# Routing the last feed-forward layer of a four-layer transformer by expert, on one core

## The chip, the core and the metric

The kernel runs on one core of one Trainium2 chip. A core has four compute engines that the profile names PE (TensorE, the matrix unit, whose weight loads stand in rows of their own as PEld), DVE (VectorE), ACT (ScalarE) and POOL (GpSimd), and SP (SyncE), which here issues transfers and waits. They run side by side and meet in semaphores; data moves between the core's memory and DRAM over 16 DMA engines. The metric is the device time of one execution, in microseconds (us), as the median of several runs.

## What is computed

`x` is 1024 tokens by 128 columns (4 sequences of 256), float32. Eight blocks follow each other, four attentions on a small context and four mixtures of experts, each `x = x + block(layernorm(x))`. The one that changes is the last:

```python
logits = x @ Wr                                   # 8 choices per token
probs = softmax(logits)
p, ind = the largest of probs and its index
out = 2 * p * swiglu(x, expert[ind])              # nothing is added where ind is 7
out = out + swiglu(x, shared)                     # every token
# swiglu(x, Wu, Wg, Wd) = ((x @ Wu) * silu(x @ Wg)) @ Wd, 128 -> 512 -> 128
```

So there are seven routed experts and one shared one; of the eight products that could be formed for a token, at most two enter the result.

## The kernel before, in words

The program is written engine by engine: each function adds to the instruction streams of PE, ACT, DVE, POOL and SP, each stream runs in its own order, and every order and every wait is written out by hand. `program` (L1597 to L1764) calls the blocks in turn. `load_constants` (L107) starts the first loads; `context` (L236) prepares keys and values from the context, with the first work of POOL, DVE and PE; each `normalize` (L183) computes the layer norm of `x_res` (`k.X`) on DVE and POOL, transposes it on PE (L223) and copies the transpose to `xT` on ACT (L230).

`ffn3` (L1521) is the last block. It computes all eight experts for all 1024 tokens. The tokens are two halves of 512. A loop over four pairs of experts forms, for each expert and half, the up and the gate product: four chunks of 128 hidden columns, each chunk two products of 128 by 512. `split_product` (L657, its matmul on L661) forms a product in three passes over operands split in a high and a low part (`wh`/`wfl` for the weights, split by POOL on L688 and L690; `xTh`/`xTl` for the input, on L675 and L681), so a chunk is six matmuls. ACT applies Silu to the gate (L1571), DVE multiplies it with up (L1580). `down_product` (L723, its matmul on L727) multiplies the 512 hidden columns with the down weights in plain float32: 16 products of 128 by 128 for a half, and the trace shows two MATMUL instructions for each. DVE adds the result to `x_res`, scaled by the token's weight for this expert (L738). The order of units on PE is written out by hand:

```python
            up(0, 0)
            up(0, 1)
            down(0, 0)
            up(1, 0)
            down(0, 1)
            up(1, 1)
            down(1, 0)
            down(1, 1)
```

PE's only other work there is the router: eight small products of logits (L591) ahead of the loop; DVE turns them into the choice and the weights (L610 to L647), after it has formed the low parts of the input (L681).

The weights of two experts are in memory at a time; SP loads the next ones when the down products that read the old have ended (`load_experts`, L786, its transfers on L796 and L800). SP waits for the result at the end, and one transfer of 512 KB stores it (L1762).

Three streams matter for what the change moves. POOL runs `load_constants`, `context`, `normalize` and the weight splits in program order. SP runs the loads in program order, and L121 waits until the constants have landed. DVE runs the router's steps and then the multiplications of the loop.

## Time and profile before

| | us |
|---|---|
| three runs, median (lowest to highest) | 1411.57 (1409.82 to 1412.72) |
| the profiled execution, span of its records | 1411.0 |
| PE busy in the span | 1132.7 |
| DVE, ACT, POOL busy in the span | 736.7, 510.2, 217.4 |

The profile gives a span and no second time beside it. The page adds up each engine's busy time; the chain of waits follows the work that ended last back to the start; the timeline lists instructions in order with the idle time before them; the groups add up the instructions of one line; the windows give busy time and the granted clock of PE for stretches of the span (1.00 is 2.4 GHz, 0.50 is 1.2 GHz). All times in rows are from the start of the span.

### The profile page before, as it was taken

What the parts mean: (1) busy time and instruction counts of PE and PEld (TensorE: products, weight loads), DVE (VectorE), ACT (ScalarE), POOL (GpSimd) and SP (SyncE); (2) the same over time, 40 slices, a digit from 0 to 9 for tenths busy, and PEclk for the clock granted to TensorE, in tenths of its full rate; (3) what the DMA queues carried; (4) which work ended last, traced back from release to release, by engine and by line L of the source; (5) the groups of instructions that cost most, each with busy time, mean ns of one, the idle gap of its engine ahead of it and who ended that gap; (6) DMA issues with size and microseconds to landing.
All of it is one profiled execution on the core that took longest, in us unless ns stands there. A gap on an engine that the chain in (4) does not pass through costs nothing.

```text
span 1411.0 us, 21310 instructions
## 1 busy us (share of the span) xinstructions
PE 1132.7 (80%) x6436; PEld 863.4 (61%) x6436; DVE 736.7 (52%) x3068; ACT 510.2 (36%) x1160; POOL 217.4 (15%) x202
## 2 busy tenths in 40 slices
PE   2332633799888889988998889788998988689998
PEld 1121422699755559975655555676787777368887
DVE  3798987311355551135564846676347552544443
ACT  1213312244255554335564646233233132223221
POOL 2423221011000101110000200122212120201110
PEclk8556665799899989999999999799999999679999
DMA  4000000011000010130000000001110001001110
GB/s 172 1 1 1 0 1 1 1 45 45 30 0 0 0 60 31 45 134 1 1 0 0 0 0 0 1 1 45 46 60 0 15 15 43 3 0 46 45 45 15
DMA packets 9338, 33.43 MB, mean 24 GB/s; under 512 B 1082, under 2 KB 3522, under 8 KB 8258
## 3 DMA queue, kind: packets, MB, share of 16 engines
q1 hardware_dynamic: 8400, 28.71, 5.7%
q10 hardware_dynamic: 882, 4.11, 0.8%
q8 instruction: 19, 0.31, 0.1%
q14 instruction: 37, 0.30, 0.1%
HBM read 32.29 MB, written 0.52 MB: 23 GB/s over the span
## 4 chain that ended last, share of the span: by engine, by line
PE 64%; DVE 9%; ACT 4%; issue 4%; POOL 2%; DVEq 0%; ACTq 0%; POOLq 0%
PE ps L661 23%; PE ps L727 16%; PE ps L978 4%; PE ps L944 3%; ACT a_probs L1028 2%; PE ps L963 2%; PE ps L927 2%; DVE f_z L1421 2%; PE ps L1001 2%; PE ps L915 2%; PE ps L919 1%; DVE stat L1410 1%; POOL r L179 1%; PE ps L965 1%; PE ps L1356 1%
## 5 line engine op out<-in xcount | busy, mean ns | idle before, releaser
L727 PEld LDWEIGHTS ps<-wf_sb,f_h 128*128 128x128 f32 x2048 | 236.4, 193 | 3.5
L727 PE MATMUL ps<-wf_sb,f_h 128*128 128x128 f32 x2048 | 236.8, 276 | 0.0
L738 DVE SCALAR_TENSOR_TENSOR x_res<-ps,r_comb,x_res 128x128 f32<-128x128 f32 x256 | 72.2, 345 | 292.9 <-PE ps L727 292.7
L661 PE MATMUL ps<-f_xT_low,f_w_high 128*128 128x512 f32 x320 | 136.4, 426 | 2.8 <-ACT f_h L1381 1.3
L661 PE MATMUL ps<-xhat_r,wf_sb_r 128*128 128x512 f32 x320 | 129.3, 404 | 0.0
L661 PE MATMUL ps<-xhat_r,f_w_high 128*128 128x512 f32 x320 | 128.9, 403 | 0.0
L1028 ACT ACTIVATE a_probs<-ps,a_negmax 128x320 f32<-128x320 f32 x192 | 98.8, 526 | 80.6 <-DVE a_negmax L1073 80.6
L1073 DVE TENSOR_REDUCE a_negmax<-ps 128x1 f32<-128x320 f32 x192 | 80.8, 484 | 38.6 <-PE ps L950 31.1
L407 PE MATMUL ps<-consts_sb,a_prob 128*128 128x128 f32 x64 | 14.9, 409 | 96.2 <-POOL a_prob L570 77.7
L978 PE MATMUL ps<-a_probsT,a_v 128*64 128x256 f32 (+1 forms) x576 | 80.9, 399 | 4.6 <-ACT a_oT L1033 4.6
L661 PEld LDWEIGHTS ps<-f_xT_low,f_w_high 128*128 128x128 f32 x320 | 62.3, 195 | 27.2 <-DVE f_h L1580 12.8
L963 PE MATMUL ps<-consts_sb,a_probs 128*128 128x128 f32 x384 | 69.1, 282 | 12.0 <-ACT a_probsT L1043 6.8
L688 POOL CAST f_w_high<-wf_sb 128x512 fp32r<-128x512 f32 (+1 forms) x32 | 23.6, 738 | 356.0 <-DMA wf_sb<-wf_dram 355.9
L1381 ACT ACTIVATE f_h<-ps,vecs_sb 128x512 f32<-128x512 f32 x64 | 43.1, 691 | 96.3 <-PE ps L661 95.7
L1571 ACT ACTIVATE f_z<-ps 128x512 f32<-128x512 f32 x64 | 38.4, 599 | 102.9 <-PE ps L661 100.5
L520 DVE MATCH_REPLACE8 a_w<-a_top,a_w 128x64 f32<-128x64 f32 x384 | 75.0, 220 | 0.1
L944 PE MATMUL ps<-a_k,a_q 64*128 64x320 f32 x384 | 66.8, 459 | 8.6 <-DVE a_k L1062 4.3
L407 PEld LDWEIGHTS ps<-consts_sb,a_prob 128*128 128x128 f32 x64 | 11.8, 213 | 99.8 <-POOL a_prob L570 80.6
L661 PEld LDWEIGHTS ps<-xhat_r,f_w_high 128*128 128x128 f32 x320 | 62.0, 194 | 15.6
L1580 DVE TENSOR_TENSOR f_h<-ps,f_z 128x512 f32<-128x512 f32 x64 | 44.3, 692 | 50.6 <-ACT f_z L1571 50.2
L661 PEld LDWEIGHTS ps<-xhat_r,wf_sb_r 128*128 128x128 f32 x320 | 62.4, 195 | 10.9
L1083 DVE TENSOR_SCALAR a_probs<-a_probs,a_sums 128x320 f32<-128x320 f32 x192 | 66.2, 408 | 1.7
(220 smaller groups left out, 2084.5 us busy)
## 6 DMA issues: line engine op xcount, KB each, us to landing
wf_sb<-wf_dram SPq DMA_DIRECT2D x24, 512.0 KB, 3.5
wf_sb<-wf_dram SPq DMA_DIRECT2D x8, 768.0 KB, 4.1
ws_sb<-ws_dram SPq DMA_DIRECT2D x4, 1024.0 KB, 5.5
wa_sb<-wa_dram ACTq DMA_DIRECT2D x1, 2048.0 KB, 8.2
ws_sb<-ws_dram SPq DMA_DIRECT2D x4, 512.0 KB, 6.1
wa_sb<-wa_dram SPq DMA_DIRECT2D x1, 1280.0 KB, 5.6
consts_sb<-consts_dram ACTq DMA_DIRECT2D x1, 1102.0 KB
rows_sb<-rows_dram SPq DMA_DIRECT2D x1, 1024.0 KB, 9.3
```

The lines of the kernel that those rows point to most:

```text
L520: nc.vector.match_replace(k.w[:, tt, h, :], top[:, h, :], src[:, tt, h, :], imm_value=NEG).then_inc(s_top, 1)
L661: mm = nc.tensor.matmul(out, w, x, start=(n == 0), stop=(n == len(passes) - 1))
L727: mm = k.nc.tensor.matmul(k.ps[:, 4 + half, tt * P:(tt + 1) * P], h[:, half, f, tt * P:(tt + 1) * P], w(f), start=(f == 0), stop=(f == FC ...
L738: k.nc.vector.scalar_tensor_tensor(k.X[:, t, :], k.ps[:, 4 + half, tt * P:(tt + 1) * P], k.comb[:, t, bass.ds(e, 1)], k.X[:, t, :], ALU.mu ...
L944: mm = nc.tensor.matmul(k.ps[:, m, 0:KEYS], k.aq[64 * hh:64 * hh + 64, j, qt * P:(qt + 1) * P], k.ak[64 * hh:64 * hh + 64, j, :], start=Tr ...
L963: nc.tensor.transpose(k.ps[:, 4 + hh, c * S + qt * P:c * S + (qt + 1) * P], prob[:, c * P:(c + 1) * P], const(k, "ident"))
L978: mm = nc.tensor.matmul(k.ps[64 * hh:64 * hh + 64, 7, 0:S], k.av[0:rows_, c, h * 64:(h + 1) * 64], k.apt[0:rows_, j % 2, hh, c, :], start= ...
L1028: nc.scalar.activation(k.ap[:, slot, :], k.ps[:, m, 0:KEYS], ACT.Exp, bias=k.anm[:, slot:slot + 1], scale=1.0, accum_out=k.asm[:, slot:slo ...
L1073: v.tensor_reduce(k.anm[:, slot:slot + 1], k.ps[:, m, 0:KEYS], AX, ALU.max, negate=True)\
L1083: v.tensor_scalar(k.ap[:, slot, :], k.ap[:, slot, :], k.asm[:, slot:slot + 1], None, ALU.mult).then_inc(s_pn, 1)
L1381: m = a(k.h[:, half, f, :], src, ACT.Gelu, bias=v("up_b", 4 * FC, e * FC + f), scale=1.0)
L1580: nc.vector.tensor_tensor(k.h[:, ju % 2, f, :], k.ps[:, 2 * (f % 2), :], k.gate[:, f % 2, :], ALU.mult).then_inc(s_h, 1)
```

## The change

The last feed-forward block is written anew. The shared expert is still computed for all tokens in split products, as eight chunks and two down products, and added to `x_res`. The routed part is computed only for the chosen expert:

- The router's choice becomes a 0/1 matrix in bfloat16. `ranks` on PE counts, by 16 small products with a triangular and a full matrix of ones, how many tokens of the same expert stand ahead of each token and how many each expert has. DVE turns this into a slot for each token (`pos`), so that the tokens of an expert lie together and each expert begins a new tile of 128 slots; 14 tiles (`SLOTS3`) hold every case. The expert of each tile (`eid`) is computed too.
- POOL writes the normalized rows, with two columns more (the weight, and the token's number), to a DRAM scratch by eight indirect DMAs of 128 rows. SP reads the scratch back in four transfers of up to four tiles.
- For each of the 14 tiles PE reads the tile's expert from memory into a register (`value_load`) and addresses the weights with it. It forms gate and up as two float32 products with the rows as the stationary operand and 512 weight columns moving, transposes the product back in four transposes, and multiplies with the down weights in four products of 128 by 128. ACT does Silu and scales the tile's result by the weight (`y_out`), DVE the multiplication and the copy of the transpose. SP stores the results in slot order to a second scratch, in four transfers.
- When all are stored, POOL reads them back in token order by eight indirect DMAs; DVE adds them to `x_res` in two halves, and each half is stored by a transfer of its own.
- The weights of all eight experts are loaded ahead into one tile `w3` (`expert_weights3`), shared first, when the third feed-forward block has ended. POOL splits only the shared expert's.
- At the start, SP also fills the first scratch from an input of zeros (998 KB) and a part of the second; the constants grow by 224 columns (112 KB); POOL fills two 128 by 128 matrices, and waits for the constants for one of them before its work in `context`.
- Semaphores that were one per layer are shared by layers with a base count (`csem`, `base`); this touches the waits of the other feed-forward blocks and of `attention12` in their counts alone.

The core of the diff (left out are ACT's and DVE's per-tile waits, which follow the pattern of PE's, the middle of DVE's slot computation, and the bookkeeping of semaphores):

```diff
-                  ("cos1", N), ("sin1", N), ("cosq3", S), ("sinq3", S), ("cosk3", N), ("sink3", N)):
+                  ("cos1", N), ("sin1", N), ("cosq3", S), ("sinq3", S), ("cosk3", N), ("sink3", N),
+                  ("before", P), ("tiles", E), ("below", E * E), ("starts", 16), ("token", T)):
...
+SLOTS3 = (T * P + (E - 1) * (P - 1)) // P
+WIDE = D + 2
...
-    engine.wait_ge(sem, count + CREDIT)
+    engine.wait_ge(sem, count + base(sem))
...
         sp.dma_start(k.rowv[:, NROW_FIRST:NROW], d["rows"][NROW_FIRST:NROW].partition_broadcast(P)).then_inc(k.s_rows, 16)
+        sp.dma_start(k.xs_dram[:, :], d["empty"]).then_inc(k.s_empty, 16)
+        sp.dma_start(k.y_dram[SLOTS3 * P:, :], d["empty"][0:P, 0:D]).then_inc(k.s_empty, 16)
...
+        pool.memset(k.all16[:, :], 1.0).then_inc(k.s_ranks, 1)
+        pool.wait_ge(k.s_const, CONSTS_LOADED)
+        nc = k.nc
+        nc.gpsimd.tensor_copy(k.before16[:, :], const(k, "before")).then_inc(k.s_ranks, 1)
...
+    xh = k.xh if wide is None else wide[:, :, 0:D]
...
+def expert_weights3(k, before):
+
+    s_w, s_split = {"shared": k.sem("f3_shared_loaded"), "routed": k.sem("f3_routed_loaded")}, k.sem("f3_shared_split")
+
+    @k.block.sync
+    def _(sp):
+        before(sp)
+        sp.dma_start(k.w3[:, E - 1, :], k.d["wf3"][E - 1, :, :]).then_inc(s_w["shared"], 16)
+        for e in range(E - 1):
+            sp.dma_start(k.w3[:, e, :], k.d["wf3"][e, :, :]).then_inc(s_w["routed"], 16)
+
+    @k.block.gpsimd
+    def _(pool):
+        w = k.w3[:, E - 1, 0:2 * F]
+        pool.wait_ge(s_w["shared"], 16)
+        k.nc.gpsimd.tensor_copy(k.ws2l[:, 0:2 * F], w).then_inc(s_split, 1)
+        pool.wait_ge(s_split, 1)
+        k.nc.gpsimd.tensor_tensor(k.ws2l[:, 2 * F:4 * F], w, k.ws2l[:, 0:2 * F].bitcast(F32), ALU.subtract).then_inc(s_split, 1)
+    return s_w, s_split
+
+def ffn3(k, s_xT, first):
...
     @k.block.tensor
     def _(pe):
+        for t in range(T):
+            s_xT(pe, t // TB)
+            mm = nc.tensor.matmul(k.ps[:, ROUTE, t * E:(t + 1) * E], k.xT[:, t * P:(t + 1) * P], k.wr[:, 3, :],
+                                  start=True, stop=True)
+        mm.then_inc(s_lg, 1)
...
+        def shared_up(half, f):
+            n = 4 * half + f
+            if f == 0:
+                pe.wait_ge(s_lo, b_lo + half + 1)
+            if n == 0:
+                pe.wait_ge(s_split, 2)
+            if n >= 2:
+                pe.wait_ge(s_h, n - 1)
...
+        def ranks():
+            pe.wait_ge(k.s_ranks, 2)
+            pe.wait_ge(s_oh, 1)
+            out = lambda a, n: k.ps[:, ROUTE, a:a + n]
+            oh = lambda a, b: k.oh16[:, a:b, :]
+            nc.tensor.matmul(out(T * E, T * E), k.before16[:, :], oh(0, T), start=True, stop=False)
+            for s in range(1, T):
+                nc.tensor.matmul(out(T * E + s * E, (T - s) * E), k.all16[:, :], oh(0, T - s), start=False, stop=(s == T - 1))
+            for t in range(T):
+                mm = nc.tensor.matmul(out(2 * T * E, E), k.all16[:, :], oh(t, t + 1), start=(t == 0), stop=(t == T - 1))
+            mm.then_inc(s_rank, 1)
+
+        shared_up(0, 0)
+        shared_up(0, 1)
+        ranks()
+        shared_up(0, 2)
+        shared_up(0, 3)
+        shared_up(1, 0)
+        shared_down(0)
+        shared_up(1, 1)
+        shared_up(1, 2)
+        shared_up(1, 3)
+        shared_down(1)
+
+        def rows_T(c):
+            a, b = chunks[c]
+            pe.wait_ge(s_xs[c], 16)
+            if c == 1:
+                pe.wait_ge(s_eid, 1)
+            if c >= 2:
+                pe.wait_ge(s_acc, c - 1)
+            for s in range(a, b):
+                mm = nc.tensor.transpose(k.ps[:, TBANK[c], (s - a) * P:(s - a + 1) * P], k.xs[:, s, 0:D], ident)
+            mm.then_inc(s_tr, 1)
+
+        expert = {}
+
+        def up(s):
+            pe.wait_ge(s_xsT, s // 4 + 1)
+            if s == 0:
+                pe.wait_ge(s_eid, 1)
+                pe.wait_ge(s_w["routed"], 16 * (E - 1))
+                pe.wait_ge(s_h, 8)
+            if s >= 2:
+                pe.wait_ge(s_eh, s - 1)
+            expert[s] = pe.value_load(k.eid[0:1, s:s + 1], min_val=0, max_val=E - 1)
+            w = k.w3[:, bass.ds(expert[s], 1), :].rearrange("p o n -> p (o n)")
+            x = k.xsT[:, s * P:(s + 1) * P]
+            for g in (1, 0):
+                nc.tensor.matmul(k.ps[:, 2 * (s % 2) + g, :], x, w[:, g * F:(g + 1) * F], start=True, stop=True).then_inc(s_u, 1)
+
+        def turn(s):
+            pe.wait_ge(s_eh, s + 1)
+            if s < 2:
+                pe.wait_ge(s_xsT, s + 1)
+                if s == 1:
+                    pe.wait_ge(s_rows, 16 * T)
+            else:
+                pe.wait_ge(s_te, s - 1)
+            for f in range(FC):
+                mm = nc.tensor.transpose(k.ps[:, 6 + s % 2, f * P:(f + 1) * P], k.eh[:, s % 2, f * P:(f + 1) * P], ident)
+            mm.then_inc(s_t, 1)
+
+        def down(s):
+            pe.wait_ge(s_te, s + 1)
+            if s < 2:
+                pe.wait_ge(s_xsT, s + 3)
+            else:
+                pe.wait_ge(s_y, s - 1)
+            w = k.w3[:, bass.ds(expert[s], 1), 2 * F:3 * F].rearrange("p o n -> p (o n)")
+            for f in range(FC):
+                mm = nc.tensor.matmul(k.ps[:, 4 + s % 2, 0:D], k.ehT[:, s % 2, f * P:(f + 1) * P], w[:, f * P:(f + 1) * P],
+                                      start=(f == 0), stop=(f == FC - 1))
+            mm.then_inc(s_d, 1)
+
+        rows_T(0)
+        rows_T(1)
+        up(0)
+        rows_T(2)
+        rows_T(3)
+        up(1)
+        turn(0)
+        for s in range(2, SLOTS3):
+            up(s)
+            turn(s - 1)
+            down(s - 2)
+        turn(SLOTS3 - 1)
+        down(SLOTS3 - 2)
+        down(SLOTS3 - 1)
...
+        def y_out(s):
+            act.wait_ge(s_d, s + 1)
+            nc.scalar.activation(k.ey[:, s, :], k.ps[:, 4 + s % 2, 0:D], ACT.Identity, scale=k.xs[:, s, D:D + 1],
+                                 bias=0.0).then_inc(s_y, 1)
...
+        for half in range(2):
+            dve.wait_ge(s_hi, b_hi + half + 1)
+            cols = slice(half * 512, (half + 1) * 512)
+            v.tensor_tensor(xl[:, cols], k.xT[:, cols], xh[:, cols].bitcast(F32), ALU.subtract).then_inc(s_lo, 1)
...
+        dve.wait_ge(s_rank, 1)
+        rank = k.ps[:, ROUTE, T * E:2 * T * E].rearrange("p (t e) -> p t e", e=E)
+        count = k.ps[:, ROUTE, 2 * T * E:2 * T * E + E]
+        st.add(v.tensor_tensor(k.over[:, :, :], count.unsqueeze(2).to_broadcast([P, E, E]),
+                               const(k, "tiles").unsqueeze(1).to_broadcast([P, E, E]), ALU.is_gt))
+        st.wait()
...
+        v.tensor_copy(k.pos[:, :], k.posf[:, :]).then_inc(s_pos, 1)
+        v.tensor_copy(k.eid[:, 0:SLOTS3], k.eidf[:, :]).then_inc(s_eid, 1)
...
+        for n in range(5):
+            shared_h(n)
+        shared_sum(0)
+        for n in range(5, 8):
+            shared_h(n)
+        shared_sum(1)
...
+        for half in range(2):
+            dve.wait_ge(s_back[half], 16 * HALF)
+            dve.wait_ge(s_acc, 2)
+            x = k.X[:, HALF * half:HALF * (half + 1), :]
+            v.tensor_tensor(x, x, k.er[:, HALF * half:HALF * (half + 1), :], ALU.add).then_inc(s_sum, 1)
...
+    @k.block.gpsimd
+    def _(pool):
+        pool.wait_ge(k.s_empty, 32)
+        pool.wait_ge(s_pos, 1)
+        for t in range(T):
+            nc.gpsimd.indirect_dma_start(out=k.xs_dram[:, :], out_offset=bass.IndirectOffsetOnAxis(ap=k.pos[:, t:t + 1], axis=0),
+                                         in_=k.xw[:, t, :], in_offset=None).then_inc(s_rows, 16)
+        pool.wait_ge(s_sent, 16 * len(chunks))
+        for t in range(T):
+            nc.gpsimd.indirect_dma_start(out=k.er[:, t, :], out_offset=None, in_=k.y_dram[:, :],
+                                         in_offset=bass.IndirectOffsetOnAxis(ap=k.pos[:, t:t + 1], axis=0))\
+                .then_inc(s_back[t // HALF], 16)
+
+    @k.block.sync
+    def _(sp):
+        sp.wait_ge(s_rows, 16 * T)
+        for c, (a, b) in enumerate(chunks):
+            sp.dma_start(k.xs[:, a:b, :], k.xs_dram[a * P:b * P, :].rearrange("(s p) c -> p s c", p=P)).then_inc(s_xs[c], 16)
+        for a, b in chunks:
+            sp.wait_ge(s_y, b)
+            sp.dma_start(k.y_dram[a * P:b * P, :].rearrange("(s p) d -> p s d", p=P), k.ey[:, a:b, :]).then_inc(s_sent, 16)
+    return s_sum
...
-        first = split_first_weights(k, 3, 2 * F)
-        s_xT = normalize(k, ready)
-        ready = ffn3(k, s_xT, ready_ff, first)
-        give_credits(k)
+        first = expert_weights3(k, ready_ff)
+        s_xT = normalize(k, ready, wide=k.xw)
+        s_sum = ffn3(k, s_xT, first)
...
         @k.block.sync
         def _(sp):
-            ready(sp)
-            sp.dma_start(d["out"].rearrange("(t p) d -> p t d", p=P), k.X[:, :, :]).then_inc(s_out, 16)
-            sp.wait_ge(s_out, 16)
+            out = d["out"].rearrange("(t p) d -> p t d", p=P)
+            for half in range(2):
+                sp.wait_ge(s_sum, half + 1)
+                t = slice(HALF * half, HALF * (half + 1))
+                sp.dma_start(out[:, t, :], k.X[:, t, :]).then_inc(s_out, 16)
+            sp.wait_ge(s_out, 32)
```

## Rows read from the trace of the kernel before

**Rows 1.** The page, its first line.
```profile
span 1411.0 us, 21310 instructions
```

**Rows 2.** Chain that ended last, 1244 to 1411: start us, us, what.
```profile
1247.56 3.21 PE ps L591 x16
1250.78 14.62 PE ps L661 x48
1265.40 3.57 PE ps L727 x32
1268.97 2.80 PE ps L661 x12
...
1398.87 7.16 PE ps L727 x64
```

**Rows 3.** Windows: start:end us, length, busy us (x instructions) per engine, PEclk, DMA share, GB/s.
```profile
1195.00:1201.00 6.00, 2.48 (x8) 1.44 (x8) 3.38 (x18) 1.69 (x3) 2.50 (x4) 0.50 0.72 262
...
1250.50:1256.20 5.70, 5.70 (x15) 4.12 (x15) 4.44 (x36) 2.23 (x4) 0.00 (x0) 0.50 0.00 0
1256.20:1407.00 150.80, 149.23 (x884) 124.16 (x884) 61.32 (x126) 42.25 (x69) 20.52 (x12) 1.00 0.09 32
```

**Rows 4.** Groups by line, 1250.5 to 1407.5: xcount | busy us, mean ns | idle before.
```profile
L727 PE MATMUL ps<-wf_sb,f_h 128*128 128x128 f32 x512 | 59.1, 275 | 0.0
L661 PE MATMUL ps<-xhat_r,wf_sb_r 128*128 128x512 f32 x128 | 51.5, 402 | 0.0
L1580 DVE TENSOR_TENSOR f_h<-ps,f_z 128x512 f32<-128x512 f32 x64 | 44.3, 692 | 50.6 <-ACT f_z L1571 50.2 <-DVE r_comb L647 0.3
L1571 ACT ACTIVATE f_z<-ps 128x512 f32<-128x512 f32 x64 | 38.4, 599 | 102.9 <-PE ps L661 100.5 <-DVE f_h L1580 2.4
```

**Rows 5.** Timeline of DVE, 1250.7 to 1254.9: start us, us, engine line op.
```profile
1250.82 0.23 DVE L610 COPY r_lg<-ps 128x64 f32<-128x64 f32 x1 [0.71 <-PE ps L591]
...
1253.47 0.22 DVE L622 TENSOR_TENSOR r_oh<-consts_sb,r_ixf 128x64 f32<-128x64 f32 x1
...
1254.11 0.20 DVE L638 RECIPROCAL r_sm<-r_sm 128x8 f32<-128x8 f32 x1
1254.34 0.17 DVE L641 TENSOR_SCALAR r_sm<-r_sm 128x8 f32<-128x8 f32 x1
1254.55 0.23 DVE L643 TENSOR_TENSOR r_comb<-r_comb,r_sm 128x64 f32<-128x64 f32 x1
```

**Rows 6.** Chain that ended last, 408 to 420 (an attention block at full clock).
```profile
408.70 0.22 PE ps L963 x2
...
416.59 0.86 PE ps L915 x4
```

**Rows 7.** Groups of POOL by shape, whole span.
```profile
L690 POOL TENSOR_TENSOR wf_sb_r<-wf_sb,f_w_high 128x512 fp32r<-128x512 f32 x24 | 31.2, 1299 | 1.9
L690 POOL TENSOR_TENSOR wf_sb_r<-wf_sb,f_w_high 128x1024 fp32r<-128x1024 f32 x8 | 19.0, 2373 | 0.6
```

**Rows 8.** Groups of ACT and of DVE by shape, whole span.
```profile
L1033 ACT ACTIVATE a_oT<-ps 128x256 f32<-128x256 f32 x48 | 19.4, 404 | 19.8 <-PE ps L978 19.8
...
L1092 DVE COPY a_probsT<-ps 64x512 f32<-64x512 f32 x48 | 32.5, 677 | 11.5 <-PE ps L965 11.4
```

**Rows 9.** DMA issues: op xcount, KB each, median us from issue to landing.
```profile
wf_sb<-wf_dram SPq DMA_DIRECT2D x8, 768.0 KB, 4.1
...
consts_sb<-consts_dram ACTq DMA_DIRECT2D x1, 1102.0 KB
...
out_dram<-x_res SPq DMA_DIRECT2D x1, 512.0 KB, 3.2
```

**Rows 10.** Timeline, 1406 to 1411, and of SP from 1193.
```profile
1407.42 0.40 SPq L1762 DMA_DIRECT2D out_dram<-x_res  x1
...
1194.09 1.06 SPq L796 DMA_DIRECT2D wf_sb<-wf_dram  x2
```

**Rows 11.** Timeline, 0 to 45: constants landed, and POOL's first step.
```profile
10.62 0.29 PEld L286 LDWEIGHTS ps<-consts_sb,ctx_sb 128*128 128x128 f32 x2 [10.62 <-DMA mask_u<-mask_dram]
...
11.42 0.19 POOL L177 TENSOR_SCALAR r<-mv 128x2 f32<-128x2 f32 x1 [10.00 <-DVE mv L171]
```

More of the change, by code:

```diff
@@ L1518, in ffn2 @@
     return expert_biases(k, k.bias2[:, D:2 * D], comb_ready, s_acc)
-def ffn3(k, s_xT, before, first):
-    nc, cs = k.nc, lambda n: k.csem(f"f3_{n}")
-    s_dn = cs("down")
-    s_up, s_g, s_h, s_acc = cs("up"), cs("gate"), cs("h"), cs("acc")
-    s_w, s_ws = split_weights(k, first, 2 * F)
-    x_split = split_input(k, s_xT)
-    router(k, 3, s_xT)
+def expert_weights3(k, before):
[14 more added lines that the diff above has]
+    return s_w, s_split
@@ new lines, in ffn3 @@
+def ffn3(k, s_xT, first):
+    nc = k.nc
+    sem = lambda n: k.sem(f"f3_{n}")
+    s_w, s_split = first
+    (s_lg, b_lg), (s_sub, b_sub), (s_exp, b_exp) = k.shared("router_logits", 1), k.shared("router_shifted", 1), k.shared("router_exp", 1)
+    s_oh, s_rank = sem("chosen"), sem("ranked")
+    s_pos, s_eid, s_rows, s_xs = sem("pos"), sem("experts"), sem("rows_sent"), [sem(f"rows{c}") for c in range(4)]
+    (s_hi, b_hi), (s_lo, b_lo) = k.shared("xT_high", 2), k.shared("xT_low", 2)
+    s_up, s_gate, s_h, s_dn, s_acc = sem("sh_up"), sem("sh_gate"), sem("sh_h"), sem("sh_down"), sem("sh_acc")
+    s_tr, s_xsT = sem("rows_transposed"), sem("rows_T")
+    s_u, s_g, s_eh, s_t, s_te, s_d, s_y = (sem(n) for n in ("up", "gate", "h", "h_transposed", "h_T", "down", "y"))
+    s_sent, s_back, s_sum = sem("y_sent"), [sem("y_back0"), sem("y_back1")], sem("sum")
+    chunks = [(a, min(a + 4, SLOTS3)) for a in range(0, SLOTS3, 4)]
+    ident = const(k, "ident")
+    wh, wl = k.ws2l[:, 0:2 * F], k.ws2l[:, 2 * F:4 * F]
+    xh, xl = k.ws2l[:, 4 * F:6 * F], k.ws2l[:, 6 * F:8 * F]
+    hs = lambda half, f: k.wa2[:, (half * FC + f) * 512:(half * FC + f + 1) * 512]
+    ROUTE = 7
+    TBANK = (6, 7, 4, 5)
@@ new lines, in shared_down @@
+        def shared_down(half):
+            pe.wait_ge(s_h, 4 * half + 4)
+            for tt in range(HALF):
+                for f in range(FC):
+                    mm = nc.tensor.matmul(k.ps[:, 4 + half, tt * P:(tt + 1) * P], hs(half, f)[:, tt * P:(tt + 1) * P],
+                                          k.w3[:, E - 1, 2 * F + f * P:2 * F + (f + 1) * P], start=(f == 0), stop=(f == FC - 1))
+            mm.then_inc(s_dn, 1)
+        def ranks():
[9 more added lines that the diff above has]
+            mm.then_inc(s_rank, 1)
@@ L1562, in _ @@
+        rows_T(0)
[12 more added lines that the diff above has]
+        down(SLOTS3 - 1)
     @k.block.scalar
     def _(act):
-        with act.Fori(0, E // 2) as i:
-            load_table(k, ACT.Silu)
-            for ju in range(4):
-                for f in range(FC):
-                    n = 16 * i + 4 * ju + f
-                    done(act, s_up, n + 1)
-                    done(act, s_h, n - 1)
-                    nc.scalar.activation(k.gate[:, f % 2, :], k.ps[:, 2 * (f % 2) + 1, :], ACT.Silu).then_inc(s_g, 1)
+        load_table(k, ACT.Exp)
@@ new lines, in _ @@
+        for half in range(2):
+            s_xT(act, TB * half + 1)
+            nc.scalar.activation(xh[:, half * 512:(half + 1) * 512], k.xT[:, half * 512:(half + 1) * 512], ACT.Copy).then_inc(s_hi, 1)
+        act.wait_ge(s_sub, b_sub + 1)
+        nc.scalar.activation(k.pr[:, :, :], k.pr[:, :, :], ACT.Exp).then_inc(s_exp, 1)
+        load_table(k, ACT.Silu)
+        for n in range(8):
+            act.wait_ge(s_up, n + 1)
+            if n >= 2:
+                act.wait_ge(s_h, n - 1)
+            nc.scalar.activation(k.eg[:, n % 2, :], k.ps[:, 2 * (n % 2) + 1, :], ACT.Silu).then_inc(s_gate, 1)
@@ new lines, in _ @@
+        st.wait()
+        st.add(v.tensor_reduce(k.start8[:, :], k.ahead[:, :, :], AX, ALU.add))
+        st.wait()
+        st.add(v.tensor_tensor(k.at8[:, :, :], rank, k.start8[:, :].unsqueeze(1).to_broadcast([P, T, E]), ALU.add))
+        st.add(v.tensor_tensor(k.past[:, :, :], k.start8[0:1, 1:E].unsqueeze(1).to_broadcast([1, SLOTS3, E - 1]),
+                               const(k, "starts")[0:1, 0:SLOTS3].unsqueeze(2).to_broadcast([1, SLOTS3, E - 1]), ALU.is_le))
+        st.wait()
+        st.add(v.tensor_tensor(k.at8[:, :, :], k.at8[:, :, :], k.oh16[:, :, :], ALU.mult))
@@ new lines, in turned @@
+        def turned(s):
+            dve.wait_ge(s_t, s + 1)
+            if s >= 2:
+                dve.wait_ge(s_d, s - 1)
+            v.tensor_copy(k.ehT[:, s % 2, :], k.ps[:, 6 + s % 2, :]).then_inc(s_te, 1)
+        hidden(0)
+        for s in range(1, SLOTS3):
+            hidden(s)
+            turned(s - 1)
+        turned(SLOTS3 - 1)
+        for half in range(2):
+            dve.wait_ge(s_back[half], 16 * HALF)
+            dve.wait_ge(s_acc, 2)
+            x = k.X[:, HALF * half:HALF * (half + 1), :]
+            v.tensor_tensor(x, x, k.er[:, HALF * half:HALF * (half + 1), :], ALU.add).then_inc(s_sum, 1)
@@ L1793, in constants @@
     put("cosk3", a), put("sink3", b)
+    put("before", p[:, None] < np.arange(P)[None])
+    put("tiles", P * np.arange(E)[None])
+    put("below", P * (np.arange(E)[None, :] < np.arange(E)[:, None]).reshape(1, -1))
+    put("starts", P * np.arange(16)[None])
+    put("token", p[:, None] + P * np.arange(T)[None])
     return c
@@ L1842, in layout @@
                                down(cat(g["L3_ffn_Wd"], g["L3_ffn_Wd_s"]))], 2)
+    empty = np.zeros(((SLOTS3 + 1) * P, WIDE), np.float32)
+    empty[:, D + 1] = np.full(len(empty), 1 << 20, np.uint32).view(np.float32)
+    a["empty"] = empty
     return {n: np.ascontiguousarray(v) for n, v in a.items()}
```

197 lines of the change are left out of this document (127 added, 70 removed).

## The prediction, made before the changed kernel was run

> **What bounds the kernel now.** I read the chain that ended last first, since the change sits at the end of the program. From 1250.8 us to the last add it is PE alone: split products on L661 and down products on L727 take turns, twelve of the first in 2.80, 32 of the second in 3.57, with hardly a gap [rows 2]. The windows say the same: PE busy 149.2 of 150.8 at full clock, after 5.7 at half clock [rows 3]. The groups give the amount: 512 instructions on L727 and three groups of 128 on L661 [rows 4], 155 us of the 1411.0 [rows 1]. DVE's and ACT's work (0.69 and 0.60 a chunk) lies beside it. So what the change leaves for PE, and what waits it puts in a row ahead of and behind PE, make the new time. Everything ahead of the block's router stays but for the start.
>
> **The start.** The constants grow from 1102 to 1214 KB [rows 9]; they landed with the other first loads by 10.6, so a tenth more of this one, some 4% of all, is 0.4. POOL now waits for them and casts one matrix before `context`; it had begun at 11.4, 0.8 after the landing [rows 11], so its wait costs little. I take **+0.6** in all (0 to 1.5). The 1 MB fill goes out behind the first loads on SP; the loads behind it are used only after 40 us. Sharing semaphores changes counts: nothing.
>
> **Weights ahead.** SP issues eight loads of 768 KB at 1194 instead of two [rows 10]. Two landed 4.1 after issue [rows 9], and the stretch moved 262 GB/s [rows 3]: 6.3 MB takes some 24, so they land by 1220. The block needs them after 1254. POOL's one split (its subtraction 2.4 [rows 7]) has the place of two. Nothing, and even if it took twice as long.
>
> **From the logits to the slots.** The router is as before until DVE has the choice, 1253.7 [rows 5]. But DVE now forms the low parts of the input after that, not before: 0.69 for the first [rows 4]. PE starts its shared chunks at 1254.5 where it had started at 1250.8: 3.7 idle, and again at half clock. Two chunks of six at twice 0.233 [rows 2]: 5.6, to 1260.1. The 16 count products: eight logit products (16 instructions) took 3.2 [rows 2], these have one instruction each: 1.6 (0.5 to 3.2), to 1261.7. DVE's slot computation has eight steps that wait for each other, 0.22 from start to start [rows 5], and three beside them: 2.4, `pos` at 1264.1. **Behind this, in DVE's order, stands the first multiplication of the shared chunks**, and the third chunk on PE waits for it: PE is idle again until 1265.0. I take two more chunks at half clock (5.6, to 1270.6), one at full (1.4), the first down product (3.57, to 1275.6), three chunks at 1.5, the round over ACT and DVE (0.60 + 0.69 and two handovers, 1.5) and the second down product: **1285.2**. If the clock comes back at once it is 2.8 earlier.
>
> **The scatter** runs beside this. No row shows an indirect DMA. Lower bound for what one holds POOL: the issue of a plain one on SP, 0.40 [rows 10]; upper: POOL's largest subtraction of this size class, 2.37 [rows 7]. I take 1.3, between them, as POOL's 128 by 512 subtraction [rows 7], since both ends are far and the work per row is POOL's own. Eight: 10.4, to 1274.5. Landing: the store of 512 KB needs 3.2 from issue, 2.8 after it [rows 9, 10]; to 1277.3. SP's read of the first four tiles, another 3.2: 1280.5. PE comes to it at 1285.2, so it is hidden, with 4.7 to spare: up to 1.9 for each transfer. Beyond that each 0.1 costs 0.8.
>
> **The tiles.** A float32 product of 256 columns is two instructions, four in 0.86 at full clock [rows 6]: 512 columns cost 0.86 a product, 1.72 for gate and up. Four transposes at 0.11 [rows 6]: 0.44. Four down products, eight instructions at 3.57/32 [rows 2]: 0.89. Together **3.05 a tile**. ACT needs 0.60 and the scaling (under 0.40, the row for 256 columns [rows 8]), DVE 0.69 and the copy, 0.68 [rows 4, 8]: 1.0 and 1.4, less than PE, and the order on PE leaves them a whole tile: the transposes of a tile come 3.05 after its products, and Silu and multiplication need 1.5 of that. So PE sets the pace. First rows: four transposes and ACT's copy, 1.3, to 1286.5; then 14 times 3.05 and six more transposes, 43.4, to 1329.9; last scaling and a handover, **1330.4**. The register load: no row has one. Below, it costs nothing: PE's stream can reach it when the tile before last has been multiplied, some 1.9 ahead of its products. Above, it holds PE for 2 us in each tile, 28. I take 0, as the lead is that of this order of work.
>
> The Trainium skill, DMA: Bandwidth & Descriptors, section on latency and other measured facts, gives a floor of some 600 ns for a tensor load; no run here shows it. By that it stays within the lead, and if nothing hid it the sum would be 1360.9.
>
> **The way home** has no cover. SP's last store 3.2, to 1333.6. POOL waits for all four stores, then eight indirect reads: 10.4, to 1344.0, and 2.8 to land: 1346.8. DVE's last add 0.9, to 1347.7. The store and the end: before, 3.6 from the issue to the end of the span [rows 1, 10]: 1351.3. With the start 1351.9, **59.1 less** than the span of 1411.0. The median lies 0.57 above that span, so 1352.5.
>
> For one such transfer the same page of the Trainium skill, section on the anatomy of one DMA on the gpsimd path, gives about 2.0 us plus the bytes at 436 GB/s, 2.15 for 64 KB, most of it completion. If the eight did not overlap, the way home would have 17.2 in place of 13.2 and the sum would be 1356.5; the trace has no such transfer to weigh it by.
>
> **Rivals.** *The indirect transfers hold POOL long or wait for each other.* For: their index is read by POOL, and nothing in the trace tells how it makes 128 rows' addresses. Against: POOL's small steps take 0.2 to 1.3. At 2.37 each [rows 7] the way home gains 8.6, and the scatter ends at 1289.1, 3.9 too late: 1365. At 3.2 each, end to end [rows 9], 12.4 and 7.8: 1372.7. Chance 0.2.
>
> *The register load stops PE.* For: the weights' address hangs on it, and PE can't go on in its own stream. Against: the lead of 1.9. At 1 us not hidden, 14: 1366.5; at 2, 1380.5. Chance 0.2.
>
> *The clock stays low.* PE has gaps at every hand-over until the tiles run, and short ones after. At 1.2 GHz the tiles take twice as long, +43: 1396. Against: a stretch that keeps PE busy had full clock after 5.7 us [rows 3]. Chance 0.05. If the tiles do not work as planned (each waiting for its own round over DVE, ACT and the transposes), the time is near this too; that the change doesn't do what it says I see no way for, as the tile count is written down: 0.01 for about no change.
>
> *Slower than before.* One mechanism: an indirect transfer handles its 128 rows one by one. At c us each the way home gains 8(c - 1.3), and the scatter 8c - 15.1 beyond its cover; together they eat the 59.1 from c = 5.3 on, 41 ns a row. At 6 us it is 1423. No row of POOL's comes near for 128 rows. Chance 0.03.
>
> **Numbers.** The forecast has 0.51: 1352.5. Its own bounds: at 0.4 a transfer the way home is 7.2 shorter, the clock gives 2.8, the start 0.6 and the landings some 2: 1340. Upward the range takes in both main rivals: **1339 to 1381**. What is left out is the clock, the slower side and part of the rivals' tails. Faster 0.96, within 0.2% (2.8 us, about what a measurement of this kernel can tell from no change) 0.01, slower 0.03.
>
> **What would show it.** Right: PE idle about 3.7 ahead of the shared chunks and 3 around the slot computation; the first rows back before the second shared down product ends; 14 tiles in 43 at full clock; some 21 from the last tile to the end, more than half of it the eight reads. Wrong: waits of PE ahead of the row transposes (scatter), a gap at each tile's first product (register load), PEclk of 0.5 in the tiles, or a tail over 30.

## The result, and the profile of the changed kernel

The changed kernel takes 1346.78 us (median of 4 runs, 1345.47 to 1348.4), the kernel before 1411.69 beside it (1409.82 to 1412.72): a ratio of 0.9541, 95% interval 0.9528 to 0.9555. The forecast was 1352.5, range 1339 to 1381. The profiled executions span 1346.6 and 1411.0 [rows 1]: 64.4 less, where the sum had said 59.1. So the direction and the mechanism held, and 5.3 us are to be accounted for, term by term.

The start first: timeline from 9 us. What stood at 10.62 and 11.42 [rows 11] stands at 11.38 and 12.19, 0.8 later (in the profiled executions of the other runs below, which start in the same way, the first of the two stands 0.2 to 0.6 later).

```profile
11.38 0.29 PEld L306 LDWEIGHTS ps<-consts_sb,ctx_sb 128*128 128x128 f32 x2 [11.38 <-DMA mask_u<-mask_dram]
...
12.19 0.19 POOL L196 TENSOR_SCALAR r<-mv 128x2 f32<-128x2 f32 x1 [0.75 <-DVE mv L190]
```

Then PE's timeline from the router to the second tile (start us, us, line and operation; in brackets PE's idle time and what ended it). The router's first product is at 1247.98.

```profile
1247.98 3.42 PE L1586 MATMUL ps<-wr_sb,xT 128*128 128x8 f32 x16
...
1254.82 5.49 PE L681 MATMUL ps<-ws_sb_r 128*128 128x512 f32 x12 [3.42 <-DVE ws_sb_r L1768]
1260.11 0.26 PE L1617 MATMUL ps<-e_chosen,before 128*128 128x64 bf16 x1
...
1260.39 0.34 PE L1621 MATMUL ps<-e_chosen,all 128*128 128x8 bf16 x8
1263.75 6.06 PE L681 MATMUL ps<-ws_sb_r 128*128 128x512 f32 x18 [3.02 <-DVE wa_sb L1805]
1269.71 3.84 PE L1608 MATMUL ps<-e_w,wa_sb 128*128 128x128 f32 x32
1273.31 4.71 PE L681 MATMUL ps<-ws_sb_r 128*128 128x512 f32 x18
1279.43 3.84 PE L1608 MATMUL ps<-e_w,wa_sb 128*128 128x128 f32 x32 [1.41 <-DVE wa_sb L1805]
1283.10 1.04 PE L1644 MATMUL ps<-consts_sb,e_rows 128*128 128x128 f32 x8
1285.41 1.98 PE L1661 MATMUL ps<-e_w,e_xT 128*128 x4 [1.28 <-ACT e_xT L1721]
```

Both foreseen pauses are there, 3.42 for the low parts (L1768) and 3.02 for the first multiplication that stands behind the slot calculation (L1805). The transposes of the rows (L1644, 1283.10) follow the shared expert's last product with no wait for the rows: the scatter is hidden. Ahead of the first tile PE waits 1.28, which the sum had not had in full.

The windows show the clock (start:end us, length, busy us (x instructions) of PE, PEld, DVE, ACT, POOL, granted clock as a share of 2.4 GHz, DMA share, GB/s).

```profile
1254.80:1260.80 6.00, 5.91 (x28) 4.37 (x28) 1.15 (x6) 1.05 (x2) 0.00 (x0) 0.55 0.01 3
1260.80:1263.70 2.90, 0.00 (x0) 0.00 (x0) 2.66 (x13) 0.15 (x1) 0.00 (x0) 0.99 0.00 0
1263.70:1269.70 6.00, 5.95 (x18) 4.35 (x18) 1.98 (x3) 1.20 (x2) 4.54 (x5) 0.72 0.14 44
1269.70:1283.00 13.30, 11.85 (x83) 10.37 (x83) 3.45 (x5) 2.39 (x4) 3.40 (x4) 1.00 0.32 90
1285.40:1329.70 44.30, 43.84 (x230) 29.49 (x230) 18.13 (x28) 14.38 (x30) 0.00 (x0) 1.00 0.06 19
1329.70:1346.60 16.90, 0.00 (x0) 0.00 (x0) 1.38 (x2) 0.00 (x0) 7.61 (x8) 0.57 0.26 71
```

Where [rows 3] had PE at work through 156.5 us, there are now 28.3 for the shared expert with its pauses, 2.3 for the first rows, 44.3 for the tiles, with PE busy in 43.84, and 16.9 at the end in which PE and ACT have nothing to do and DVE only two additions. The groups of the tiles' stretch answer to [rows 4]:

```profile
L1661 PE MATMUL ps<-e_w,e_xT 128*128 x56 | 26.4, 595 | 1.3 <-ACT e_xT L1721 1.3
L1683 PE MATMUL ps<-e_w,e_hT 128*128 x112 | 14.9, 277 | 0.0
...
L1824 DVE TENSOR_TENSOR e_h<-ps,e_gate 128x512 f32<-128x512 f32 x14 | 9.7, 692 | 25.4 <-ACT e_gate L1727 20.2 <-PE ps L1661 5.2
```

The routed experts now have 112 down instructions, where they had 448 of the 512, at the same 277 ns (275 before), and 14 multiplications on DVE at the same 692, where they had 56 of the 64: the saving is work left out, not work done faster. For PE a tile is even dearer than 128 tokens of one expert were: 3.05 against 2.3, a quarter of 24 split products at 5.6 and 32 down instructions at 3.57 [rows 2]. But there are 14 of them instead of 56. The way home, in the timeline of the end:

```profile
1329.29 0.37 ACT L1731 ACTIVATE e_y<-ps,e_rows 128x128 f32<-128x128 f32 x1 [0.69 <-PE ps L1683]
1329.68 0.36 SPq L1863 DMA_DIRECT2D routed_rows<-e_y  x1
1331.78 0.99 POOL L1852 DMA_INDIRECT e_routed<-routed_rows,e_pos  x1 [57.76 <-DMA routed_rows<-e_y]
...
1340.58 0.95 POOL L1852 DMA_INDIRECT e_routed<-routed_rows,e_pos  x1 [0.30 <-issue]
1343.18 0.69 DVE L1841 TENSOR_TENSOR x_res<-x_res,e_routed 128x512 f32<-128x512 f32 x1 [4.34 <-DMA e_routed<-routed_rows,e_pos]
```

Each indirect read holds POOL for 0.95 and the next begins 0.30 later, 1.25 from start to start. The DMA issues (number, KB each, median us from issue to landing) answer to [rows 9]:

```profile
e_w<-wf_dram SPq DMA_DIRECT2D x8, 768.0 KB, 9.5
...
routed_rows<-e_y SPq DMA_DIRECT2D x3, 256.0 KB, 2.3
...
out_dram<-x_res SPq DMA_DIRECT2D x2, 256.0 KB, 2.4
...
rows_by_expert<-e_x,e_pos POOLq DMA_INDIRECT x8, 2.3
routed_rows<-e_y SPq DMA_DIRECT2D x1, 128.0 KB, 1.8
e_routed<-routed_rows,e_pos POOLq DMA_INDIRECT x8, 2.5
```

A warning on the chain of waits, with which the reading of the kernel before began. Here it follows POOL back from the last reads and puts 57.5 us down to "issue":

```profile
1274.01 57.54 issue
1331.56 1.21 POOLq L1868
```

POOL has nothing to do in that time, it waits for the four stores of the results. The chain lost the releaser there; what sets the end between 1274 and 1331 has to be taken from PE's timeline and the windows.

### The profile page after: what moved, and what is told of

Read it like the earlier page. It is cut to its first block, busy times and chain, and to the rows that moved or that the text cites. A ratio compares the mean times of both kernels' runs of the same rounds, so it can differ in the third digit from the quotient of the medians.

```text
span 1346.6 us, 19901 instructions
## 1 busy us (share of the span) xinstructions
PE 1046.6 (78%) x5906; PEld 784.8 (58%) x5906; DVE 701.4 (52%) x2989; ACT 487.0 (36%) x1130; POOL 209.0 (16%) x206
## 4 chain that ended last, share of the span: by engine, by line
PE 56%; DVE 10%; issue 8%; ACT 4%; POOL 3%; DMA 0%; DVEq 0%; POOLq 0%; ACTq 0%
PE ps L681 18%; PE ps L746 13%; PE ps L996 4%; PE ps L962 3%; ACT a_probs L1046 3%; PE ps L981 3%; PE ps L945 2%; DVE f_z L1440 2%; PE ps L1019 2%; PE ps L933 2%; PE ps L937 1%; DVE stat L1429 1%; POOL r L198 1%; PE ps L983 1%; PE ps L1375 1%
## 5 line engine op out<-in xcount | busy, mean ns | idle before, releaser
L746 PEld LDWEIGHTS ps<-wf_sb,f_h 128*128 128x128 f32 x1536 | 177.5, 193 | 2.5
L746 PE MATMUL ps<-wf_sb,f_h 128*128 128x128 f32 x1536 | 177.8, 276 | 0.0
L681 PE MATMUL ps<-f_xT_low,f_w_high 128*128 128x512 f32 x192 | 80.8, 421 | 2.2 <-ACT f_h L1400 1.3
L681 PE MATMUL ps<-xhat_r,wf_sb_r 128*128 128x512 f32 x192 | 78.4, 409 | 0.0
L1400 ACT ACTIVATE f_h<-ps,vecs_sb 128x512 f32<-128x512 f32 x64 | 43.0, 690 | 96.3 <-PE ps L681 95.7
L681 PE MATMUL ps<-xhat_r,f_w_high 128*128 128x512 f32 x192 | 77.5, 404 | 0.0
L876 ACT ACTIVATE f_h<-ps,vecs_sb 128x512 f32<-128x512 f32 x64 | 43.7, 689 | 51.4 <-PE ps L681 50.5
L981 PEld LDWEIGHTS ps<-consts_sb,a_probs 128*128 128x128 f32 x384 | 46.1, 142 | 22.9 <-DVE a_probs L1101 19.6
L996 PEld LDWEIGHTS ps<-a_probsT,a_v 128*64 128x64 f32 (+1 forms) x576 | 33.7, 136 | 41.6 <-issue 35.3
L876 ACT ACTIVATE f_h<-ps 128x512 f32<-128x512 f32 x64 | 38.2, 598 | 51.8 <-PE ps L681 46.8
L1061 ACT ACTIVATE a_probsT<-ps 128x512 f32<-128x512 f32 x96 | 52.5, 609 | 11.7 <-PE ps L983 11.7
```

The source lines that it names most:

```text
L681: mm = nc.tensor.matmul(out, w, x, start=(n == 0), stop=(n == len(passes) - 1))
L746: mm = k.nc.tensor.matmul(k.ps[:, 4 + half, tt * P:(tt + 1) * P], h[:, half, f, tt * P:(tt + 1) * P], w(f), start=(f == 0), stop=(f == FC ...
L876: nc.scalar.activation(k.h[:, ju % 2, f, :], k.ps[:, f, :], func, bias=b, scale=1.0).then_inc(s_h, 1)
L981: nc.tensor.transpose(k.ps[:, 4 + hh, c * S + qt * P:c * S + (qt + 1) * P], prob[:, c * P:(c + 1) * P], const(k, "ident"))
L996: mm = nc.tensor.matmul(k.ps[64 * hh:64 * hh + 64, 7, 0:S], k.av[0:rows_, c, h * 64:(h + 1) * 64], k.apt[0:rows_, j % 2, hh, c, :], start= ...
L1061: nc.scalar.activation(k.apt[:, j % 2, hh, 0:2, :], k.ps[:, 4 + hh, :].rearrange("p (c q) -> p c q", c=2), ACT.Copy).then_inc(s_ta, 1)
```

## The experiments

The profiled executions differ by up to 4.5 us in what comes ahead of this block, so traces are compared from the router's first product (L1586 above) to the end of the span: 98.6 in the changed kernel. Medians stand beside it, against 1346.78; ratios are to the kernel before.

**1. The way home without indirect reads.** SP reads the scratch back in two plain transfers.

```diff
-pool: wait s_sent; 8 x indirect_dma_start(er[:, t, :] <- y_dram[pos[:, t]])
+sp:   wait s_sent; 2 x dma_start(er[half] <- y_dram[half * 512:(half + 1) * 512])
```

> Left out: the results are read back in the order of the slots, not of the tokens. Theory: the way home is uncovered and its eight indirect reads are most of it. In the changed kernel the last rescaled tile is ready at 1329.7 us, the last store has landed about 1.9 later, the eight reads take 10.0 from the first start to the last end and the last lands 1.6 after its end. Two plain reads of 256 KB need two issues of about 0.4 and a landing of about 2.3, so the sum starts near 1335 instead of 1343.2: -8 to -9, a time near 1338. Rival: the reads are cheap and the wait is mostly landings and the other transfers, which two plain reads have as well: -3 at most, 1344.

Measured: 1337.55 (1336.66 to 1338.74), ratio 0.9477 (0.9461 to 0.9493); from the router 90.6, so -8.0, and -9.2 by medians. The timeline of its end:

```profile
1325.57 0.37 ACT L1731 ACTIVATE e_y<-ps,e_rows 128x128 f32<-128x128 f32 x1 [0.74 <-PE ps L1683]
1327.81 0.93 SPq L1862 DMA_DIRECT2D e_routed<-routed_rows  x2
1330.37 0.69 DVE L1841 TENSOR_TENSOR x_res<-x_res,e_routed 128x512 f32<-128x512 f32 x1 [6.12 <-DMA e_routed<-routed_rows]
...
1331.37 0.69 DVE L1841 TENSOR_TENSOR x_res<-x_res,e_routed 128x512 f32<-128x512 f32 x1 [0.31 <-DMA e_routed<-routed_rows]
```

From the last rescaled tile to the first read it is 1.9, as with the indirect reads (2.1); then both reads are done in 3.6 (the second addition starts at 1331.37), where eight indirect ones needed 11.4. The theory holds: the eight reads, one behind the other on POOL, are over half of the way home.

**2. The scatter twice.** The same eight writes go to a second scratch first.

```diff
+for t in range(T): indirect_dma_start(xs2_dram[pos[:, t]] <- xw[:, t, :])
 for t in range(T): indirect_dma_start(xs_dram[pos[:, t]] <- xw[:, t, :])
```

> All eight indirect writes are issued to a second scratch first, and then again to the real one. Theory: the scatter lies under the shared expert with 4.1 us to spare (first rows landed near 1278.9, TensorE takes them up at 1283.0), so eight more at 1.26 from start to start (10.1) cost 10.1 - 4.1 = 6.0: 1352.8. Rival: the scatter is already on the path that sets the end: +10.1, 1356.9. Second rival: the rows are taken up much earlier than they are needed and the tiles wait for something else: below +2, under 1349.

Measured: 1354.39 (1352.42 to 1355.8), ratio 0.9596 (0.958 to 0.9612), +7.6; from the router 107.1, +8.5. PE's timeline, and two of its windows:

```profile
1283.89 2.04 PE L1644 MATMUL ps<-consts_sb,e_rows 128*128 128x128 f32 x8 [4.94 <-DMA e_rows<-rows_by_expert]
```
```profile
1283.90:1290.00 6.10, 5.32 (x12) 2.83 (x13) 0.00 (x0) 1.79 (x3) 0.00 (x0) 0.50 0.27 75
1290.00:1296.00 6.00, 6.00 (x30) 3.70 (x29) 2.86 (x5) 2.07 (x4) 0.00 (x0) 0.97 0.02 4
```

Now PE waits for the rows. From the router's first product the transposes stand at 40.4 instead of 35.1: +5.3. The writes added 10.1, so the slack was 4.8 us; I had forecast 4.7 and expected 4.1 here. But then comes a price that neither theory had: after the pause of 4.94 PE has the lower level of its clock for 6.1 us (0.50, 1.2 GHz), the eight transposes take 2.04 instead of 1.04, and the fourteen tiles end 7.6 later, not 5.3. (The other 0.9 is on the way home: the first read starts 0.5 later behind the last tile, and one of the reads took 1.45.) So the scatter is hidden, and uncovering it costs more than the time by which it is late.

**3. Weights at a fixed address.** No register load, no address from it.

```diff
-expert[s] = pe.value_load(eid[0:1, s:s + 1]);  w = w3[:, bass.ds(expert[s], 1), :]
+expert[s] = s % (E - 1);                       w = w3[:, expert[s], :]
```

> Left out: the tile's expert; tile s uses the weights of expert s mod 7 at an address fixed in the program, so that the register load and the address from it fall away. Theory: TensorE is busy through the period of 3.05 and the load is done beside its matmuls: no change, 1346.8 within 0.5. Rival: the load and the address hold TensorE's queue for the 0.24 shown ahead of each tile's first weight load: 14 x 0.24 = -3.4, 1343.4.

Measured: 1345.07 (1344.33 to 1346.21), ratio 0.953 (0.9514 to 0.9546), -1.7; from the router 97.5, -1.1. Its times overlap the changed kernel's, so the rows have to decide. Neither theory nor rival: the period is 3.05 with and without the load, and the 0.24 ahead of weight loads stands in this run's rows too, so it is not the load's. But PE's first tile starts sooner:

```profile
1280.21 1.04 PE L1644 MATMUL ps<-consts_sb,e_rows 128*128 128x128 f32 x8
1281.55 1.98 PE L1661 MATMUL ps<-e_w,e_xT 128*128 128x512 f32 x4 [0.31 <-ACT e_xT L1721]
```

It waits 0.31 for the copied rows instead of 1.28: 0.97 less. The changed kernel's trace has the loads themselves, on the line of the register load (L1657; shortest, median and longest in ns, then start of the first and the last in us):

```profile
L1657 PEldq TENSOR_LOAD <-e_expert x14: 297/302/492, 1284.4 to 1321.4; - x14
```

The first begins at 1284.4, when the copied rows are there, and takes 0.49; with the address worked out from it, the tile's weights follow at 1285.41, 1.0 later. The other thirteen take about 0.30 and begin 1.1 to 2.2 ahead of their tile's first product, beside the products of the tiles before. The new theory: the first load alone stands on the path, for it is queued behind the wait for those rows, with nothing ahead of it to hide it. Run 9 tests that with the load left in.

**4. Low parts first.** DVE forms the low parts of x ahead of the router's steps, as it did in the kernel before.

```diff
+for half in range(2): wait s_hi; xl[half] = xT[half] - xh[half]
 wait s_lg; lg = copy(ps); max; max_index; oh16 = (iota8 == ixf)
-for half in range(2): wait s_hi; xl[half] = xT[half] - xh[half]
```

> Only the place on VectorE changes: the two low parts of x are formed ahead of the router's steps, as in the kernel before. Theory: the 3.4 us in which TensorE waits for them ahead of the shared expert's first chunk go away, and the choice of expert, later by 2 x 0.64, is still ready before the two first chunks at the lower clock end, so everything behind moves up: -3.2, 1343.6. Rival: the slot calculation becomes the late one and the chunk behind it starts when it did: -1 or less, 1346. Second rival: the lower clock lasts longer, because TensorE starts from a shorter pause: between.

Measured: 1342.82 (1341.38 to 1344.32), ratio 0.9508 (0.9492 to 0.9524), -4.0; from the router 95.1, -3.6. Its shared expert begins right after the router's products, and all behind it moves up; the pause of 3.02 is as long as it was. The forecast's 3.7 for this reordering is confirmed by taking it back.

**5. Two gated products ahead of the slot calculation.**

```diff
+for n in range(2): shared_h(n)
 wait s_rank; over; tiles8; ahead; start8; at8; posf; pos; eid
-for n in range(5): shared_h(n)
+for n in range(2, 5): shared_h(n)
```

> Only the place on VectorE changes: the first two gated products of the shared expert are formed ahead of the slot calculation, which so starts about 0.9 us later. Theory: TensorE no longer pauses 3.0 us behind the ranks, and does not fall to the lower clock after the pause; but then the rows come last, 4.1 us of slack less the 3.0 to 4.3 that TensorE gains and the 0.9 by which they are later, so the gain ends where the rows arrive: about -3.0, 1343.8, with a short wait of TensorE for the rows. Rival: the pause was covered by the scatter anyway, whose rows are what the tiles wait for: +0.9, 1347.7. Second rival: the wait for the rows lowers the clock again, as it did with the doubled scatter: -1 to 0.

Measured: 1342.48 (1340.8 to 1344.26), ratio 0.9518 (0.9503 to 0.9532), -4.3; from the router 94.8, -3.8. PE's timeline and windows:

```profile
1256.83 3.03 PE L681 MATMUL ps<-ws_sb_r 128*128 128x512 f32 x12
...
1260.83 1.62 PE L681 MATMUL ps<-ws_sb_r 128*128 128x512 f32 x6 [0.97 <-DVE wa_sb L1780]
...
1275.58 0.60 PE L1644 MATMUL ps<-consts_sb,e_rows 128*128 128x128 f32 x4
1276.41 0.66 PE L1644 MATMUL ps<-consts_sb,e_rows 128*128 128x128 f32 x4 [0.23 <-DMA e_rows<-rows_by_expert]
```
```profile
1251.00:1256.80 5.80, 5.80 (x27) 4.31 (x28) 1.79 (x6) 0.87 (x2) 0.00 (x0) 0.52 0.01 3
1256.80:1260.00 3.20, 3.06 (x19) 2.19 (x16) 2.60 (x12) 1.02 (x3) 0.00 (x0) 1.00 0.00 0
1260.00:1265.80 5.80, 4.97 (x39) 4.74 (x39) 1.98 (x5) 1.09 (x2) 3.96 (x4) 1.00 0.11 34
```

More than expected, for the gain has two parts. The pause of 3.0 shrinks to 0.97, and PE keeps through it the full clock that it has from 1256.8 on: twelve products take 3.03, where the changed kernel, after its pause, had a mean of 0.72 over 6.0 us and needed 6.06 for eighteen. And the slack was larger than 4.1, so the rows still come in time: the second group of them is waited for by 0.23, the first not at all. Here the slack is used up.

**6. Results written home tile by tile.** The token's number is already in column D + 1 of each row; the scratch in token order is zeroed at the start.

```diff
+pool: for s in range(SLOTS3): wait s_y >= s + 1
+        indirect_dma_start(t_dram[xs[:, s, D + 1]] <- ey[:, s, :], bounds_check=T * P - 1, oob_is_err=False)
+sp:   wait all of them; 2 x dma_start(er[half] <- t_dram[half])
-sp:   4 stores of ey to y_dram;  pool: 8 x indirect_dma_start(er <- y_dram[pos])
```

> Each tile's results are written by an indirect write to a scratch in token order as soon as the tile is rescaled, by the token number that travelled with the row; rows of empty slots have a number out of bounds and are dropped; the whole is read back by two plain reads. Theory: 13 of the 14 writes lie under the tiles (1.26 of 3.05 each), and behind the last tile stand one write (about 0.5 to its start, 0.96, landing 1.6), two reads of 256 KB (2.3 to 2.6), an addition and the store: 8.5 instead of 16.9, -8.4, 1338.4. Rival: the writes of single rows land slowly, or wait for the dropped rows: the last write lands 4 or 5 us later and half of the gain is gone, 1342.

Measured: 1339.92 (1338.24 to 1341.14), ratio 0.9496 (0.9482 to 0.9511), -6.9; from the router 92.2, -6.4. Eleven writes lie under the tiles. The last three results come 1.1 to 1.4 apart, since no other tile's gate and up products lie between them, and the last writes follow each other at 1.3:

```profile
1326.66 0.37 ACT L1731 ACTIVATE e_y<-ps,e_rows 128x128 f32<-128x128 f32 x1 [0.75 <-PE ps L1683]
...
1327.97 0.98 POOL L1853 DMA_INDIRECT routed_by_token<-e_y,e_rows  x1 [0.30 <-issue]
1330.14 0.93 SPq L1864 DMA_DIRECT2D e_routed<-routed_by_token  x2
1333.05 1.50 DVE L1841 TENSOR_TENSOR x_res<-x_res,e_routed 128x512 f32<-128x512 f32 x2 [7.72 <-DMA e_routed<-routed_by_token]
```

From the last rescaled tile it is 10.4 to the end, not the 8.5 expected and not 16.9: the last write starts 0.9 after it and not 0.5 (the writes under the tiles, which have no queue, start 0.8 after their tile), the reads need 2.9 from issue to the addition and not 2.3 to 2.6, and from the first addition to the end it is 4.35, where the sum had left about 3 for one addition and the store.

**7. Results added into the output.** x plus the shared expert's product is stored to the output under the tiles; each tile's write adds to it.

```diff
+sp:   store X (with the shared product) to out, by halves
+pool: wait both; for s: indirect_dma_start(out[xs[:, s, D + 1]] += ey[:, s, :], ..., compute_op=ALU.add)
-(scratch y_dram, reads back, last additions and stores)
```

> As the write home by token, but into the output itself, adding: x plus the shared expert's product is stored to the output under the first tiles, and each tile's indirect write adds its rows there. Theory: nothing but one indirect write stands behind the last tile: about 0.5 to its start, 0.96, landing 1.6 to 2.5, so the end is near 1333 instead of 1346.6: -13.5, 1333.3. Rival: an adding write reads its destination first and lands much later, by more than a tile's period, so that writes queue behind each other: -8 or less, 1339.

Measured: 1335.66 (1334.06 to 1336.62), ratio 0.9464 (0.945 to 0.9479), -11.1; from the router 87.8, -10.8.

```profile
1327.28 0.37 ACT L1730 ACTIVATE e_y<-ps,e_rows 128x128 f32<-128x128 f32 x1 [0.74 <-PE ps L1682]
1327.83 1.55 POOL L1848 DMA_INDIRECT out_dram<-e_y,e_rows  x1 [0.30 <-ACT e_y L1730]
1329.69 1.56 POOL L1848 DMA_INDIRECT out_dram<-e_y,e_rows  x1 [0.30 <-issue]
```

Between theory and rival: the landing is no problem (3.2 from issue, the span ends at 1333.6), but an adding write holds POOL for 1.56, 1.86 from start to start. The last three queue, and the last one starts 2.04 after its tile is ready, not 0.5.

**8 to 10. Together, and the first register load ahead.** Run 8 joins the edits of 4, 5 and 7. Run 9 is the changed kernel with one edit, shown here; run 10 joins all four.

```diff
+wait s_eid; expert[0] = pe.value_load(eid[0:1, 0:1])
 rows_T(0); rows_T(1); up(0)        # up(0) no longer loads
```

> The low parts first, the two gated products ahead of the slot calculation, and the adding write home, together. Theory: the three gains lie in different stretches of one chain and add: -3.4 - 3.0 - 13.5 = -19.9, 1326.9. Rival: the first two work on the same thing (when TensorE may go on with the shared expert) and only one of them counts, or the adding write keeps half: -14 or less, 1333.

> The changed kernel with one edit: the register with the first tile's expert is loaded ahead of the rows' transposes and no longer between the wait for the copied rows and the first matmul. Theory, from the run with fixed weights: only the first load stands on the path, where nothing is queued ahead of it, and costs the 0.97 by which that run's idle time ahead of the first tile was shorter (1.28 against 0.31); the other 13 lie beside matmuls: -0.9, 1345.9. Rival: in that run it was the address in the program, not the load, that let the first weights in early: no change, 1346.8.

> All of it: low parts first, two gated products ahead of the slot calculation, the adding write home, and the first register load moved ahead. Theory: 0.9 less than without the last edit, 1328.1. Rival: the rows arrive just when TensorE is ready for them, so that the moved load waits with the rest: no change, 1329.0.

Measured: run 8 1328.98 (1328.17 to 1329.22), ratio 0.9417 (0.9404 to 0.9429), -17.8; from the router 80.3, so -18.3, and its parts alone had given 3.6 + 3.8 + 10.8 = 18.2. They add. Run 9 1345.96 (1344.2 to 1346.92), ratio 0.9533 (0.952 to 0.9546), -0.8; from the router 97.7, -0.9, with PE's wait ahead of the first tile at 0.41:

```profile
1283.81 1.98 PE L1662 MATMUL ps<-e_w,e_xT 128*128 x4 [0.41 <-ACT e_xT L1724]
```

Its interval overlaps the changed kernel's, so the time alone would not settle it; the row does. Run 10 takes **1326.85** (1325.78 to 1328.25), ratio 0.9399 (0.9386 to 0.9412), 79.4 from the router: the fastest version found, 84.9 under the kernel before (1411.74 beside it) and 19.9 under the changed one.

## Why the prediction was right, and where its terms were off

The forecast's case is the one that happened, and its order of terms was the right one: PE's work shrinks to the shared expert and 14 tiles, and an uncovered way home stands behind it.

- **Start**: forecast +0.6, measured +0.8 there, and +0.2 to +0.6 in the other runs' profiles; the router's first product comes 0.4 later than in [rows 2] (1247.98 against 1247.56), which says little, since that product starts at 1243.51 to 1247.98 in the profiles of the runs. **Weights ahead**: a median of 9.5 from issue to landing; POOL's split of the shared weights ends at 1225.2, 29.6 ahead of their first use.
- **Logits to slots**: PE starts at 1254.82 (forecast 1254.5, with the start 1255.1), two chunks take 5.49 (5.6), the slot calculation ends 2.3 after the counts (2.4). The **count products** were mis-sized: 0.43 (1260.31 to 1260.74 in the chain) against 1.6. I had priced them by the float32 logit products.
- **The three chunks behind the pause**: 6.0 against 7.0, since the clock came back sooner than the two chunks at half clock that I took. With the counts and two small hand-overs the shared expert ends 2.7 earlier than the sum had it: 1283.1 against 1285.2 + 0.6.
- **Scatter**: each write 1.27 from start to start (forecast 1.3), slack 4.8 by run 2 (4.7). That the slack agrees is in part luck: the writes and landings end 2.8 earlier than the sum had them, and PE is ready for the rows 2.7 earlier.
- **Tiles**: 3.05 forecast, 3.05 measured, at full clock, and PE never waits in them. **The register load at 0 was wrong for one of the 14**: runs 3 and 9 show 0.9 ahead of the first tile (first rows 2.3 instead of 1.3). The lead that hides it exists only from the second tile on. The Trainium skill, DMA: Bandwidth & Descriptors, section on latency and other measured facts, has some 600 ns as the floor of a tensor load; the trace does not bear it out for these, which take 0.30 and the first 0.49 (run 3). What stood on the path, 0.87 to 0.97, is the load with the address worked out behind it.
- **Way home**: the mechanism was right and its sizes were not: 16.9 against 20.9. From the last rescaled tile to the first read 2.1 (3.2 forecast), the reads 9.75 (10.4), their landing 1.65 (2.8), the addition 0.7 (0.9), store and end 2.7 (3.6): 4.0 less. Some 3.1 of it is landings, which I had taken from the row of 512 KB [rows 9] for transfers of 64 to 256 KB; 0.65 is the reads. By the Trainium skill's fit for one such transfer (DMA: Bandwidth & Descriptors, section on the anatomy of one DMA on the gpsimd path), an estimate for 64 KB is 2.15: the measured 2.5 from issue agrees within 0.35. But the eight overlap, at 1.25 from start to start, so the other sum of the prediction, 17.2 without overlap, does not happen: 11.4 from the first start to the landing.

Together: -2.7 (shared expert), +1.0 (first load), +0.4 (tiles to the last scaling), -4.0 (way home) is the 5.3.

Of the rivals, indirect transfers of 2.37 or more and a register load that stops PE at each tile are refuted by rows and by runs 1 and 3. The low clock is refuted in the tiles (1.00), but run 2 shows it close by: a late scatter brought it, for some 6 us and not for the whole stretch. The slower side needed 5.3 us a transfer; it is 1.25.
